# Large VectorE instructions of a two-layer graph kernel read one operand from PSUM instead of SBUF

### What does this kernel compute?

```python
# layer 0: 8 edge types, mean over the edges of a node
h = jnp.einsum('nd,rdo->rno', x, W_rel)
msg = h[edge_type_8, src]
agg = jax.ops.segment_sum(msg, dst, num_segments=n)
deg = jnp.maximum(jax.ops.segment_sum(jnp.ones_like(dst), dst, n), 1.0)[:, None]
x = _layernorm(x + relu(x @ W_self_w.T + W_self_b + agg / deg))
# layer 1: 64 edge types out of 16 bases, one weight for each edge
W = jnp.einsum('rb,bio->rio', w_comp, weight)
h_all = jnp.einsum('ni,rio->nro', x, W)
msg = h_all[src, edge_type_64] * edge_weight1
out = _layernorm(x + relu(jax.ops.segment_sum(msg, dst, n) + h_bias + x @ loop_weight))
```

### Which lines change?

Instructions of VectorE that took two SBUF tensors take one of them from PSUM. In layer 0 TensorE copies the codes and the places of a quad's edges into spare columns of a PSUM bank by two matmuls with the identity (`spread_codes`), and `select` and `spot_degs` read them there; the spots read the spread keys in PSUM, and ScalarE's copies to `key_row` are gone, so that the key bank is refilled once its spots are made; the ranks are reduced into PSUM. In layer 1 the small one-hot is multiplied with the weights, and sel is the product of that and of the coefficients in PSUM; TensorE's sums of the next group's coefficients wait for sel. The constant that a list selection compares with lies in three pieces of 128, each padded by two elements. The order of the steps of a unit is changed with it.

```diff
         list_start = sb("list_start", [P, lists])
-        count16 = sb("count16", [P, UNIT_W * types0], F16)
+        count16 = sb("count16", [P, (UNIT_W * types0 // P) * (P + 2)], F16)
+        count_codes = count16[:, :].rearrange("p (j s) -> p j s", s=P + 2)[:, :, 0:P]
...
         unit_code = sb("unit_code", [P, (quads + 1) * GROUP], F16)
-        rank = sb("rank", [P, GROUP])
...
         slot_code = sb("slot_code", [P, lists])
-        key_row = [sb(f"key_row{s}", [P, QUAD * P], F16) for s in range(2)]
+        ident_b = sb("ident_b", [P, P], BF16)
...
         goff_all_ps = prod_ps[:, 0:tiles * QUAD * GROUP]
-        rank_ps = key_row_ps[:, 0:GROUP * lists]
+        quad_cols = QUAD * GROUP
+        code_ps = deg_ps[0][:, 2 * QUAD * WIDTH:2 * QUAD * WIDTH + quad_cols]
+        place_ps = deg_ps[0][:, 2 * QUAD * WIDTH + quad_cols:2 * QUAD * WIDTH + 2 * quad_cols]
+        rank_ps = deg_ps[0][:, 2 * P:2 * P + GROUP * lists]
+        rank = deg_ps[0][:, 3 * P:3 * P + GROUP]
...
         deg_summed, deg_added, deg_hot_ready = sem("deg_summed"), sem("deg_added"), sem("deg_hot_ready")
+        codes_spread = sem("codes_spread")
...
         unit_step, unit_listed, unit_ranked, unit_placed = sem("unit_step"), sem("unit_listed"), sem("unit_ranked"), sem("unit_placed")
-        unit_moved, slots_copied, keys_spread, key_row_copied = sem("unit_moved"), sem("slots_copied"), sem("keys_spread"), sem("key_row_copied")
+        unit_moved, slots_copied, keys_spread = sem("unit_moved"), sem("slots_copied"), sem("keys_spread")
...
                         sc.sem_inc(slots_copied, FIRST)
-                        sc.sem_inc(key_row_copied, FIRST * spreads)
...
                     def step(g, s4, q, within=None):
...
                             copy_slots(q)
-                            copy_keys(q, 0)
...
-                def copy_keys(q, c):
-
-                    n = min(QUAD, lists - c * QUAD) * P
-                    sc.wait_ge(keys_spread, q * spreads + c + 1)
-                    sc.wait_ge(spotted, q * duos + (2 * (c - 1) if c >= 2 else 0))
-                    sc.sem_inc(scalar_paced, 1)
-                    sc.copy(key_row[c % 2][:, 0:n], key_row_ps[:, 0:n]).then_inc(key_row_copied, 1)
-
                 def copy_list(q, i):
...
                 def copy_lists(q, first, last):
...
                         copy_list(q, i)
-                        if i in (1, 3, 7):
-                            copy_keys(q, (1, 2, 3)[(1, 3, 7).index(i)])
...
                 def finish(b, s, k, n):
...
+                def spread_codes(q):
+
+                    for ps, col in ((code_ps, code_col), (place_ps, type_col)):
+                        ins = pe.matmul(ps, ident_b[:, :], col[:, bass.ds(q * quad_cols, quad_cols)], start=True, stop=True)
+                    ins.then_inc(codes_spread, 1)
+
                 def deg_sums(q, n=2 * QUAD):
...
                         pe.wait_ge(deg_added, 2 * QUAD * q)
+                    if before_unit(l, q, QUAD - 1) and n == 2 * QUAD:
+                        unit_rank(q + 1)
...
                     ins.then_inc(deg_summed, 1)
+                    if n == 2 * QUAD:
+                        spread_codes(q + 1)
...
                 def sums(g, s4, q, firsts=None):
...
                 def unit_rank(q):
...
                     pe.wait_ge(unit_listed, q + 1)
-                    pe.wait_ge(key_row_copied, q * spreads)
...
                 def spread_keys(q, c):
...
-                    u = q
                     if c == 0:
-                        pe.wait_ge(slots_copied, u + 1)
+                        pe.wait_ge(slots_copied, q + 1)
                     else:
-                        pe.wait_ge(key_row_copied, u * spreads + c)
+                        pe.wait_ge(spotted, q * duos + 2 * c)
...
                 def sum_lists(q, first, last, after=None):
...
                         get_list(q, i)
-                        if i in (1, 3, 7):
-                            spread_keys(q, (1, 2, 3)[(1, 3, 7).index(i)])
+                        if i in (2, 6):
+                            spread_keys(q, (i + 2) // QUAD)
...
                         pe.wait_ge(offsets_taken, 6)
+                        spread_codes(0)
...
-                            pe.wait_ge(hots_ready[l], 2 * g + 1)
+                            pe.wait_ge(sel_ready[l], g + 1)
...
                             deg_sums(q)
-                        if before_unit(l, q, s4):
-                            unit_rank(q + 1)
...
                             sums(g, 2, q, ahead[0])
-                            unit_rank(q + 1)
+                            deg_sums(q)
+                            spread_keys(q, 3)
                         if s4 == 3:
-                            deg_sums(q)
...
             v.tensor_scalar(ident[:, :], iota_f[:, :], lane_f[:, 0:1], None, ALU.is_equal).then_inc(ident_ready, 1)
+            done(v.tensor_scalar(ident_b[:, :], iota_f[:, :], lane_f[:, 0:1], None, ALU.is_equal))
...
                 for j in range(UNIT_W * types0 // P):
-                    v.tensor_scalar(count16[:, j * P:(j + 1) * P], iota_f[:, :], float(j * P + 1), None, ALU.add)
+                    v.tensor_scalar(count_codes[:, j, :], iota_f[:, :], float(j * P + 1), None, ALU.add)
...
-                def select(g, s, after=None):
+                def select(g, s, after=None, at=None):
...
                     if l == 0:
+                        q, s4 = at
+                        v.wait_ge(codes_spread, q + 1)
                         v.tensor_tensor(sel[s][:, 0:GROUP * SPAN * r].rearrange("p (c w) -> p c w", w=SPAN * r),
-                                        counting(SPAN * r), along_chunks(code_col, g, SPAN * r),
+                                        counting(SPAN * r),
+                                        code_ps[:, s4 * GROUP:(s4 + 1) * GROUP].unsqueeze(2
+                                                                               ).to_broadcast([P, GROUP, SPAN * r]),
...
                         return
-                    make_coef(g, s).then_inc(hots_ready[l], 1)
...
                                     ALU.is_equal).then_inc(hots_ready[l], 1)
+                    v.wait_ge(hots_ready[l], 2 * g + 1)
+                    v.tensor_tensor(coef[s][:, :, 0:SPAN], onehot[s][:, :, :], along_chunks(weight_col, g, SPAN),
+                                    ALU.mult).then_inc(hots_ready[l], 1)
                     v.wait_ge(hots_ready[l], 2 * g + 2)
+                    v.wait_ge(coef_summed, g + 1)
+                    in_bank = coef_ps[:, 0:GROUP * r].rearrange("p (c r) -> p c r", r=r)
...
                             sel[s][:, c * SPAN * r:(c + PART) * SPAN * r].rearrange("p (c w r) -> p c w r", w=SPAN, r=r),
-                            onehot[s][:, c:c + PART, :].unsqueeze(3).to_broadcast([P, PART, SPAN, r]),
-                            coef[s][:, c:c + PART, 0:r].unsqueeze(2).to_broadcast([P, PART, SPAN, r]),
+                            coef[s][:, c:c + PART, 0:SPAN].unsqueeze(3).to_broadcast([P, PART, SPAN, r]),
+                            in_bank[:, c:c + PART, :].unsqueeze(2).to_broadcast([P, PART, SPAN, r]),
...
                                     count16[:, 0:WIDTH].unsqueeze(1).to_broadcast([P, n * PART, WIDTH]),
-                                    type_col[:, bass.ds(q * QUAD * GROUP, n * PART)].unsqueeze(2
-                                                                                         ).to_broadcast([P, n * PART, WIDTH]),
+                                    place_ps[:, 0:n * PART].unsqueeze(2).to_broadcast([P, n * PART, WIDTH]),
...
                 def add_deg(q, n=2 * QUAD):
...
                         v.wait_ge(unit_ranked, q + 1)
+                        v.wait_ge(codes_spread, q + 1)
...
                         v.wait_ge(unit_step, done_before + 3)
-                        v.tensor_reduce(rank[:, :], list_rank[:, :, :], AX.X, ALU.add).then_inc(unit_step, 1)
+                        v.tensor_reduce(rank, list_rank[:, :, :], AX.X, ALU.add).then_inc(unit_step, 1)
...
                 def spot_lists(q, d):
...
-                    v.wait_ge(key_row_copied, q * spreads + d // 2 + 1)
+                    v.wait_ge(keys_spread, q * spreads + d // 2 + 1)
...
                     v.tensor_tensor(spot[d % 2][:, 0:n * m * P].rearrange("p (l j s) -> p l j s", l=n, j=m),
-                                    key_row[d // 2 % 2][:, at:at + n * P].rearrange("p (l s) -> p l s", l=n
+                                    key_row_ps[:, at:at + n * P].rearrange("p (l s) -> p l s", l=n
...
                         v.wait_ge(list_summed, q * (lists - 1) + i - 1)
-                    v.tensor_scalar(unit_sel[i % 2][:, :], count16[:, :], slot_code[:, i:i + 1], None, ALU.is_equal
+                    v.tensor_scalar(unit_sel[i % 2][:, :].rearrange("p (j s) -> p j s", s=P), count_codes, slot_code[:, i:i + 1], None, ALU.is_equal
...
                         spot_types(0)
-                    select(0, 0)
```

(34 more changed lines are left out.)

### What does the profiler show before the change?

One profiled execution on the slowest core, in us unless ns is written; L12 is line 12 of the kernel. 1 busy time (PEld: TensorE's weight loads), 2 busy tenths in 40 slices (PEclk: granted clock), 3 DMA queues, 4 the chain that ended last, 5 costly groups with the idle time before them and its releaser, 6 DMA issues.

```text
span 3794.1 us, 72623 instructions
## 1 busy us (share of the span) xinstructions
PE 3084.2 (81%) x21718; PEld 2365.2 (62%) x22019; DVE 1637.8 (43%) x4393; ACT 861.1 (23%) x2238; POOL 2866.3 (76%) x2861
## 2 busy tenths in 40 slices
PE   5598898888998889886887887777787887877777
PEld 3466566665665666655666666666666666666666
DVE  5454554555555555553333333333333333333333
ACT  1233333333333333330111111111110101101111
POOL 7777777777777777757777777777777777777775
PEclk6699999998989999995666667676766667766776
DMA  5211221222122112112111212122221212222221
GB/s 163 74 50 48 56 55 50 55 56 56 48 56 55 52 52 55 52 48 57 53 52 52 58 52 57 52 58 54 55 58 52 58 52 58 58 52 54 55 58 47
DMA packets 144289, 216.34 MB, mean 57 GB/s; under 512 B 49238, under 2 KB 97794, under 8 KB 144076
## 3 DMA queue, kind: packets, MB, share of 16 engines
q0 software_dynamic: 91136, 186.83, 18.8%
q10 hardware_dynamic: 33900, 16.84, 1.6%
q1 hardware_dynamic: 19040, 9.93, 1.0%
HBM read 205.71 MB, written 10.89 MB: 57 GB/s over the span
## 4 chain that ended last, share of the span: by engine, by line
POOL 50%; issue 23%; PE 20%; DMA 4%; DVE 2%; ACT 1%; POOLq 1%; ACTq 0%; DVEq 0%
POOL rows L541 50%; PE bank L977 7%; PE bank L1027 3%; PE bank L1039 3%; DMA rows<-x,index 2%; DMA rows<-x_dram,index 2%; PE bank L1062 2%; PE bank L1076 1%; PE bank L1234 1%; PE bank L1227 0%; PE bank L1015 0%; PE bank L1002 0%; PE bank L922 0%; ACT index L562 0%; PE bank L956 0%
## 5 line engine op out<-in xcount | busy, mean ns | idle before, releaser
L541 POOL DMA_INDIRECT rows<-x,index x1612 | 1571.8, 975 | 516.4 <-issue 479.1
L541 POOL DMA_INDIRECT rows<-x_dram,index x1236 | 1285.1, 1040 | 387.7 <-issue 363.3
L977 PE MATMUL bank<-sel,rows 128*128 128x128 f32 (+1 forms) x5696 | 1001.8, 349 | 519.8 <-DMA rows<-x,index 319.3
L977 PEld LDWEIGHTS bank<-sel,rows 128*128 128x128 f32 x5696 | 946.6, 258 | 667.0 <-issue 661.6
L1447 DVE TENSOR_SCALAR type_hot<-bank,lane_f 128x512 bf16<-128x512 f32 x404 | 284.2, 745 | 768.6 <-PE bank L922 768.6
L1076 PEld LDWEIGHTS bank<-win_sb,w 128*128 128x128 f32 x3200 | 527.2, 258 | 131.0 <-issue 131.0
L1076 PE MATMUL bank<-win_sb,w 128*128 128x96 f32 x3200 | 564.8, 350 | 12.0 <-DVE y L1810 12.0
L562 ACT CAST index<-src_col 128x4 uint32 (+1 forms) x718 | 137.9, 193 | 1834.5 <-PE bank L977 1827.2
L1027 PE MATMUL bank<-early,spot 128*128 128x384 bf16 x2303 | 494.6, 341 | 0.0
L1039 PE MATMUL bank<-unit_sel,unit_x 128*128 128x384 bf16 x1833 | 415.1, 337 | 3.6
L802 ACT CAST unit_x<-bank 128x384 bf16<-128x384 f32 x611 | 292.8, 479 | 359.9 <-PE bank L1027 356.1
(11 more groups left out here) (179 smaller groups left out, 1964.0 us busy)
## 6 DMA issues: line engine op xcount, KB each, us to landing
rows<-x,index POOLq DMA_INDIRECT x1612
rows<-x_dram,index POOLq DMA_INDIRECT x1236
type_row<-type_lin SPq DMA_DIRECT2D x202, 2.0 KB
x_key<-x_dram SPq DMA_DIRECT2D x1, 3120.0 KB
x_in<-x_dram ACTq DMA_DIRECT2D x12, 256.0 KB, 3.1
spot<-x_key ACTq DMA_DIRECT2D x12, 256.0 KB, 3.5
x<-y_out ACTq DMA_DIRECT2D x12, 256.0 KB
x_in<-x ACTq DMA_DIRECT2D x12, 256.0 KB
```

Of the source, the lines that this page charges most:

```text
L541: gp.indirect_dma_start(rows[slot][:, i, :], None, table, bass.IndirectOffsetOnAxis(index[slot][:, i:i + 1], 0)).then_inc(rows_landed[l][s ...
L977: ins = pe.matmul(win_ps[s][:, bass.ds(firsts[i] * r, SPAN * r)], rows[slot][:, i, :], sel[s][:, i * SPAN * r:(i + 1) * SPAN * r], start=F ...
```

### What were the times without the change?

| | before |
|---|---|
| time, median of 3 | 3793.11 us |
| profiled execution: own time / span | 3795.91 us / 3794.1 us |
| GpSimd busy | 2866.3 us (76%) |
| TensorE busy | 3084.2 us (81%) |
| VectorE busy | 1637.8 us (43%) |
| ScalarE busy | 861.1 us (23%) |
| 600 to 1100 us (layer 0): TensorE, VectorE, GpSimd busy of 500 us | 448.34, 267.46, 387.00 us, granted clock 0.93 |
| 2300 to 2700 us (layer 1): TensorE, VectorE, GpSimd busy of 400 us | 308.69, 142.20, 304.90 us, granted clock 0.72 |
| one list selection `unit_sel` (128x384), x611 | 331 ns |
| one product `sel<-onehot,coef` of layer 1 (128x512, two for a group) | 689 ns |

### What happened to the run time?

The edit saved 2.2% of the run time.

The kernel with the change took 3712.39 us (median of 4 runs, 3710.91 to 3715.78 us) against 3794.32 us (4 runs): a ratio of 0.9783, 95% interval 0.9771 to 0.9795. It is 82 us faster; the profiled execution spans 3710.7 us instead of 3794.1 us.

A forecast was written before the change was run, and what follows sets the result against it. The prediction took GpSimd's row gathers to bound both layers. From 3793 us it took 40 us off for layer 1 and 50 us for layer 0, giving 3703; it predicted 3700 us, between 3645 and 3770 us.

The forecast's parts named there:

- Gathers bound the kernel, and two-tensor instructions hold them: Both layers: 2848 GpSimd gathers bound the kernel; VectorE instructions with two SBUF tensors stretch them, 165 us together.
- Layer 1 gives 40 of its 48 us: Layer 1: stretch costs 1612 gathers 48 us; with sel's operand in PSUM, 40 us come back.
- Layer 0 gives half of 100 us: Layer 0: gathers lose 100 of 117 us stretch; TensorE's 78 us per 1000 us row waits limit the gain to 50.
- its way to the slower side: Layer 0: slower spots, selections and one key bank make lists the pace; 140 us more, about 3890 us; slower 0.10.
- VectorE grows by about 7 us a quad: Layer 0: PSUM reads lengthen spots from 0.62 to 1.3 us, selections from 0.33 to 0.5; 7 us per 32 us quad.
- The dropped ScalarE copy of the keys pays part of the longer spots: Layer 0: lists wait longer for spots; dropping ScalarE's key copy pays part of that, no size given.
- The padded selection: Layer 0: a list selection on VectorE was estimated to grow from 0.33 to 0.5 us.

### Why was the prediction right?

The main cause of the 82 us: GpSimd's gathers, which paced the kernel before, are no longer held up by VectorE instructions with two SBUF tensors. Their sum fell by 160.6 us; 77.8 us of that came back as idle time of GpSimd, 76.1 us of it in layer 0, where TensorE's work and its waits for VectorE became the pace. For layer 1 a run with its part alone shows this. For layer 0 it stands on the traces: its gathers were 97 us over their free length from 300 to 1600 us before and 3 us after; no run moves layer 0's operands alone.

The forecast of 3700 us came out 12 us off, and in part by luck, as two errors work against each other: layer 1 gave 9 us more than the 40 us it was given, and layer 0 gave 16 us less than its 50 us.

- **Gathers bound the kernel, and two-tensor instructions hold them.** Right. With layer 1's sel alone moved to a PSUM operand, layer 1's gathers fell from 975 to 944 ns, layer 0's stayed at 1038 ns, and the time fell by 48 us to 3746.91 us. In 1000 us of layer 1, 81 of 102 gathers that met sel were stretched before, and none of 102 after, with sel as long as before (684 against 689 ns). The Trainium skill says the same (SBUF — State Buffer, "Who interferes with whom"): a VectorE instruction with two SBUF inputs contends with a GpSimd instruction that reads SBUF, one with at most one such input (outside the two-port modes) does not. The counts agree with it.
- **Layer 1 gives 40 of its 48 us.** It gave all: 48 us by the run with its part alone, 49 us by the traces. TensorE's later sums of coefficients had the slack that the prediction gave them: with layer 1's part alone GpSimd's waits for indices in layer 1 did not grow (35.8 against 37.3 us).
- **Layer 0 gives half of 100 us.** The step was right in kind and too high: the gathers lost 110 us, and 34 us of them were kept, not 50. TensorE's waits for rows (78 us in 1000 us) were used up, as foreseen, but 47.7 us of them came back as waits for spots before the one key bank can be refilled, and GpSimd waited 98 us instead of 24 us for indices. Three cuts on the changed kernel show what it waited for. Without TensorE's wait for spots at the key bank the time was 3657.68 us, with spots of half the length 3675.04 us, and with 13 matmuls fewer a unit 3662.80 us; they gave back 55, 37 and 50 us. So neither engine alone is layer 0's pace: TensorE's work and its waits for VectorE add up. The prediction named the key bank only in its way to the slower side, and put nothing for it in its sum; TensorE's granted clock, 0.96 instead of 0.93 in layer 0, it did not count either.
- **VectorE grows by about 7 us a quad.** Too much: a spot took 1.09 us (1.3 estimated), a selection 0.41 us (0.5). Busy time went from 267 to 334 us in a stretch of 500 us, with some 15.5 quads before and 15.6 after, which is 4 us a quad.
- **The dropped ScalarE copy of the keys pays part of the longer spots.** It did not pay for them. With the copies and the SBUF keys back and all else changed, the kernel took 3689.05 us, 23 us less than with spots from PSUM. That kernel frees the key bank after the copy and has spots of 0.62 us; ScalarE had the time (busy 23% before). What the copy alone costs no run shows.
- **The padded selection.** The prediction counted only its longer time. Without the padding the time was 3710.51 us, 2 us less, and the gathers took 951 ns, as with it. The unpadded selection has one SBUF tensor and yet held 29 gathers from 300 to 1600 us, so "two SBUF tensors" is not the only form that holds; its holds cost 1.3 us in sum, and the padded form held none.

What stays open is why spots on SBUF keys meet so few gathers in the otherwise changed kernel (28 of 251, against 136 of 241 before). There layer 0's gathers took 956 ns, near the 951 ns of spots from PSUM, so the spots' new operand is not what freed most of their 40 us in this order of the work. GpSimd there starts again after waits for TensorE, which may fix where gathers fall beside the spots; no run isolates that.

### What carries over to other kernels?

Where GpSimd's indirect DMAs are the pace, look on the timeline for gathers that are longer than the shortest, and see which VectorE instruction ends a fixed time before their end (0.81 us here). One operand of that instruction in PSUM frees them at no change of its own length if it ran at that rate anyway (sel: 689 and 684 ns). Leave alone instructions that get slower by it (spots: 0.62 to 1.09 us) where another engine waits for them. Before counting on a saving, read how much the next engine waits for the freed one in the same stage, as the most that can be gained. Here TensorE waited 110 us for rows from 200 to 1600 us, and layer 0 kept 34 us, because a new wait for a single buffer took much of it.

### What did the runs show of the hardware?

A held gather costs what is left of the instruction when the gather starts, less 0.13 us, so the cost hangs on how the two fall together: the same spots of 0.62 us cost the gathers 39.5 us in one order of the work and 5.6 us in the other. A one-tensor selection of 16-bit numbers held gathers when it read its constant in one piece (334 ns): the 29 that started 0.10 us or more after its beginning, with over 0.14 us of it left, ended 0.81 to 0.82 us after it. Read in padded pieces (407 ns) it held none of 110.
